# A gated mixture-of-experts block on one core: where logits and transposes stand in TensorE's queue

## The chip, the core and the metric

The kernel runs on one core of a Trainium2 chip. The metric is device microseconds (us) of one execution. Engines are named as in the profile: PE is TensorE's matmul side and PEld its weight load, DVE is VectorE, ACT is ScalarE, POOL is GpSimd, SP is SyncE, whose queue issues DMAs. Each engine works through its own list of instructions in order; they meet at semaphores.

## What is computed

Four sequences of 256 tokens with 256 features each. A first layer adds a learned sparse adjacency to a normalised residual; a second normalises again and adds a mixture of experts and a shared expert. Cut to what matters:

```python
# first layer: sim = (q k^T) / 16, k = 76 largest of each row kept
sparse_mask = (sim >= threshold).astype(sim.dtype)
A = jax.nn.sigmoid(sim) * sparse_mask
A = (A + jnp.swapaxes(A, -1, -2)) * 0.5
x = x + tanh(g_xattn) * ((1 - gamma) * layernorm(x) + gamma * A)
# second layer on h = layernorm(x): 8 experts of width 176, 2 chosen per token; shared expert of width 704
probs = softmax(h @ gate_w.T)
top_w, top_i = top_k(probs, 2);  top_w = top_w / sum(top_w)
moe = sum over experts of combine * ((silu(h @ w_gate) * (h @ w_up)) @ w_down)
shared = ((silu(h @ sw_gate) * (h @ sw_up)) @ sw_down) * sigmoid(h @ shared_gate_w)
x = x + tanh(g_ffn) * (moe + shared)
```

## The kernel before

Everything after the first layer is done sequence by sequence (a **group**, `g` = 0 to 3). The hidden width of all experts and of the shared expert together is cut into 16 chunks of 128 and a tail of 64. Two chunks make a **slot**; a group has nine (`m` = 0 to 8, `s = 9 g + m` in all): slots 0 to 2 hold the shared expert (slot 2 is chunk 4 and the tail), slots 3 to 8 the experts, and slot 8 has one chunk. A product of 32-bit numbers is made of three matmuls, high times high, high times low and low times high.

A slot passes through the engines like this. PE: `gate_up(s)` (L392) computes gate and up of its chunks, 12 matmuls a chunk (gate alone, 6 matmuls, for the tail), each of 128x128 weights against 256 columns. ACT: `silu(s)` (L581). DVE: `hidden(s)` (L811), the product with up, and from slot 3 on first with the routing weights `c_sb`. ACT: `hidden_hi(s)` (L597) copies the high part, POOL: `hidden_lo(s)` (L944) subtracts it for the low part. PE: `down(s)` (L425), 12 matmuls for two chunks. Gate and up have two banks, so `gate_up(s)` waits until `silu(s - 2)` and `hidden(s - 2)` are done (L398 and L399); behind slot 2 it also waits for `tail_lo` (L836), a DVE instruction. The PE's queue is written slot by slot: `gate_up(s)`, then `down(s - 2)`.

Three small pieces stand in this queue too, and all write the bank `misc`:

- `logits(g)` (L370): eight matmuls of 10 or 20 columns in slot 0. DVE's `route_first` (L772) waits for them: it copies them (`lg`, L777 and L779), finds the two largest, and makes their difference `dz` (L784 and L786). ACT turns it with a tanh (`tdz`, L634), which stands ahead of `silu` of slot 0 in ACT's queue; `route_second` (L796) makes the routing weights `comb` from it, ahead of `hidden` of slot 0 on DVE.
- `transpose_comb(g)` (L386): two transposes in slot 2. ACT copies the result out (`copy_cT`, L575) ahead of `silu` of slot 2, and SP spreads it to `c_sb` by a DMA (L275) which `hidden` of slot 3 waits for.
- `transpose_adj(g + 1)` (L353): four transposes in slot 6, of the next sequence's adjacency `adj`, two tiles that DVE makes behind `hidden` of slot 5 (`adjacency`, L700). DVE's `finish_x2` (L744) in slot 7 reads the result.

A fourth, `transpose_y(g + 1)` (L361), stands between `gate_up` and `down` in slot 8. Beside all this DVE finds the largest 76 of each row of the next sequence, in ten rounds spread over the slots (`topk_rounds`, L667). In group 0 ACT and POOL also split the weights that still arrive into high and low parts (`weights_hi` L514, `weights_lo` L937, one piece in each of the first slots).

Of the kernel before, what the change touches and what calls it, by code (L numbers as in the profile page):

```python
# [34 lines left out]
NB, NTOK, D, DC = 4, 256, 256, 64  # L35
# [43 lines left out]
def gu_at(chunk):  # L79
    return place("gu", chunk)  # L80
# [10 lines left out]
def chunks_of(m):  # L91

    if m < SH_CH // 2:
        return 2 * m, 2 * m + 1
    if m < C_SLOT:
        return SH_CH - 1, CHUNKS
    return tuple(c for c in (2 * m - 1, 2 * m) if c < CHUNKS)
# [6 lines left out]
def build(nc, x, qk_in, const, wpack, out):  # L104
# [4 lines left out]
    with ExitStack() as ctx:  # L109
# [3 lines left out]
        def sem(name):  # L113
            return ctx.enter_context(nc.semaphore(name))

        def bank(name):
# [78 lines left out]
        yhi_done, tdz_done, cT_copied, silu_done, hhi_done, whi_done = (sem(n) for n in (  # L195
            "yhi_done", "tdz_done", "cT_copied", "silu_done", "hhi_done", "whi_done"))
# [43 lines left out]
        def high_of_y(b, k):  # L240

            return 2 + k if b == 0 else b + 3

        def low_of_y(b):

            return b + 3
# [54 lines left out]
        def _(pe):  # L301
# [51 lines left out]
            def transpose_adj(b):  # L353
                for c in range(2):
                    pe.wait_ge(adj_done, 2 * b + c + 1)
                    for r in range(2):
                        last = pe.transpose(misc_ps[:, r * NTOK + c * P:r * NTOK + (c + 1) * P],  # L357
                                            adj[:, c, r * P:(r + 1) * P], ident)
                last.then_inc(adjT_ready, 1)

            def transpose_y(b):  # L361
                for r in range(2):
                    pe.wait_ge(y_done, 2 * b + r + 2)
                    for k in range(KD):
                        half = pe.transpose(misc_ps[:, k * NTOK + r * P:k * NTOK + (r + 1) * P],  # L365
                                            y[:, r, k * P:(k + 1) * P], ident)
                        if r == 1:
                            half.then_inc(yT_ready, 1)

            def logits(b):  # L370


                pe.wait_ge(yhi_done, high_of_y(b, 1))
                pe.wait_ge(ylo_done, low_of_y(b))
                pe.wait_ge(gw_split, 2)
                for r in range(2):
                    for k in range(KD):
                        at = slice(k * NTOK + r * P, k * NTOK + (r + 1) * P)
                        base = r * 2 * CW
                        pe.matmul(misc_ps[:, base:base + 2 * CW], yT_hi[:, b, at], gw[:, k, :],  # L380
                                  start=(k == 0), stop=False, skip_group_check=True)
                        last = pe.matmul(misc_ps[:, base:base + CW], yT_lo[:, b, at], gw[:, k, 0:CW],  # L382
                                         start=False, stop=(k == KD - 1), skip_group_check=True)
                last.then_inc(logit_ready, 1)

            def transpose_comb(b):  # L386
                pe.wait_ge(comb_done, b + 1)
                for r in range(2):
                    last = pe.transpose(misc_ps[0:E, r * P:(r + 1) * P], comb[:, r, :], ident)
                last.then_inc(cT_ready, 1)  # L390

            def gate_up(s, between=None):  # L392

                g, m = s // SLOTS, s % SLOTS
                if s == 1:
                    pe.wait_ge(x2_copied, 2)
                if s >= 2:
                    pe.wait_ge(silu_done, s - 1)  # L398
                    pe.wait_ge(t2_done, s - 1)  # L399
                    if (s - 2) % SLOTS == C_SLOT - 1:  # L400
                        pe.wait_ge(tail_lo_done, g + 1)
                for q, c in enumerate(chunks_of(m)):
                    n, col = gu_at(c)
                    if g == 0:
                        pe.wait_ge(whi_done, n + 1)
                        pe.wait_ge(wlo_done, n + 1)
                    banks = (gate_ps, up_ps) if c < CHUNKS else (gate_ps,)
                    for y_part, parts in ((yT_hi, (w_hi, w_lo)), (yT_lo, (w_hi,))):
                        both = [(half, k) for half in range(len(banks)) for k in range(KD)]
                        if s == 0 and q == 0:  # L410
                            both = [(half, k) for k in range(KD) for half in range(len(banks))]
                        for half, k in both:
                            if m == 0 and q == 0 and half == 0:
                                pe.wait_ge(*((yhi_done, high_of_y(g, k)) if y_part is yT_hi else (ylo_done, low_of_y(g))))
                            wk = slice(col + (half * KD + k) * P, col + (half * KD + k + 1) * P)
                            for w in parts:
                                last = pe.matmul(banks[half][s % 2][:, q * NTOK:(q + 1) * NTOK], w[:, wk],  # L417
                                                 y_part[:, g, k * NTOK:(k + 1) * NTOK],
                                                 start=(y_part is yT_hi and k == 0 and w is w_hi),
                                                 stop=(y_part is yT_lo and k == KD - 1))  # L420
                    if q == 0 and between is not None:
                        between()
                last.then_inc(gu_ready, 1)

            def down(s):  # L425
# [72 lines left out]
            first_transpose_y()  # L498
            for s in range(NSLOT):
                g, m = s // SLOTS, s % SLOTS  # L500
                gate_up(s, between={0: lambda: logits(g), 2: lambda: transpose_comb(g)}.get(m))
                if m == 8 and g + 1 < NB:
                    transpose_y(g + 1)
                if s >= 2:
                    down(s - 2)
                if m == 6 and g + 1 < NB:
                    pe.wait_ge(cT_copied, g + 1)
                    transpose_adj(g + 1)
            down(NSLOT - 2)
            down(NSLOT - 1)  # L510

# [528 lines left out]
```

## Time and profile before

| | |
|---|---|
| time, median of 3 runs | 176.95 us (176.14 to 177.49) |
| the profiled execution: its own time | 177.56 us |
| its span | 175.8 us |
| PE busy | 168.8 us, 96% of the span |
| PEld busy | 158.2 us |
| DVE busy | 132.7 us, 75% |
| ACT busy | 75.3 us |
| POOL busy | 84.6 us |

The span is what the trace covers; the execution's own time holds 1.8 us more that lies around it. Matmuls are pipelined and the ends that the profile gives them are modelled, so their durations overlap; the distance from one start to the next tells what a matmul takes of the queue.

### The profile page before, as it was taken

How to read it: one execution, taken by the hardware profiler on the slowest of the kernel's cores; microseconds unless marked ns; L12 is line 12 of the kernel's file. 1: busy time of each engine (PE TensorE's matmuls, PEld its weight loads, DVE VectorE, ACT ScalarE, POOL GpSimd, SP SyncE). 2: the span in 40 equal slices, each digit the busy share in tenths (PEclk: the TensorE clock that was granted, in tenths of full speed). 3: DMA queues.
4: the chain of work that ended last, by engine and by line, in shares of the span. 5: the costliest groups of instructions: out<-in, count | busy, mean ns of one | idle time of the engine just before them, and what ended most of it. 6: DMA issues, size and time to landing. Idle time of an engine off the chain costs nothing.

```text
span 175.8 us, 3615 instructions
## 1 busy us (share of the span) xinstructions
PE 168.8 (96%) x1322; PEld 158.2 (90%) x1322; DVE 132.7 (75%) x439; ACT 75.3 (43%) x140; POOL 84.6 (48%) x92
## 2 busy tenths in 40 slices
PE   7689989999999999999999999999999999999993
PEld 2257558999999999999999999999999999999993
DVE  0799959999998797999979797999777712433451
ACT  3579815775454443432261734322423244223330
POOL 2598929799989242532234405522352124133231
PEclk9955599999999999999999999999999999999999
DMA  4998651612000000011000000210000002010001
GB/s 136 303 402 309 176 194 23 219 23 70 0 2 6 2 0 4 10 20 60 4 0 2 4 0 0 30 44 20 0 6 0 0 4 29 5 62 0 0 0 60
DMA packets 4881, 9.77 MB, mean 56 GB/s; under 512 B 480, under 2 KB 3120, under 8 KB 4864
## 3 DMA queue, kind: packets, MB, share of 16 engines
q1 hardware_dynamic: 4816, 9.47, 18.2%
q8 instruction: 10, 0.16, 0.4%
q0 software_dynamic: 48, 0.08, 0.1%
q14 instruction: 7, 0.06, 0.1%
HBM read 7.98 MB, written 1.05 MB: 51 GB/s over the span
## 4 chain that ended last, share of the span: by engine, by line
PE 90%; DMA 4%; SPq 1%; ACT 1%; DVE 1%; issue 0%; DVEq 0%
PE gate L417 27%; PE up L417 25%; PE down L448 8%; PE down L450 8%; PE down L456 8%; DMA raw<-wpack 4%; PE gate L481 2%; PE sim_ps L313 1%; PE misc L382 1%; PE up L313 1%; PE down L313 1%; PE misc L380 1%; PE misc L365 1%; PE misc L357 1%; PE sim_ps L450 1%; PE sim_ps L456 1%
## 5 line engine op out<-in xcount | busy, mean ns | idle before, releaser
L947 POOL TENSOR_TENSOR h_lo<-h,h_hi 128x512 fp32r<-128x512 f32 (+1 forms) x36 | 42.0, 1168 | 74.8 <-ACT h_hi L607 71.7
L607 ACT ACTIVATE h_hi<-h 128x512 fp32r<-128x512 f32 (+1 forms) x32 | 19.3, 605 | 40.6 <-DVE h L825 34.2
L417 PE MATMUL gate<-yT_hi,w_hi 128*128 128x256 f32 x136 | 35.9, 287 | 0.2
L417 PE MATMUL gate<-yT_hi,w_lo 128*128 128x256 f32 x136 | 34.6, 278 | 0.0
L417 PE MATMUL up<-yT_hi,w_hi 128*128 128x256 f32 x128 | 32.3, 277 | 0.0
L417 PE MATMUL up<-yT_hi,w_lo 128*128 128x256 f32 x128 | 32.3, 276 | 0.0
L448 PE MATMUL down<-w_hi,h_hi 128*128 128x256 f32 x125 | 31.8, 283 | 0.0
L450 PE MATMUL down<-w_lo,h_hi 128*128 128x256 f32 x125 | 31.6, 281 | 0.0
L941 POOL TENSOR_TENSOR w_lo<-raw,w_hi 128x1024 fp32r<-128x1024 f32 (+1 forms) x13 | 29.8, 2298 | 1.7 <-ACT w_hi L517 0.9
L417 PE MATMUL gate<-yT_lo,w_hi 128*128 128x256 f32 x136 | 26.7, 277 | 0.0
L821 DVE TENSOR_TENSOR h<-gate,c_sb 128x512 f32<-128x512 f32 (+1 forms) x24 | 15.4, 641 | 14.8 <-ACT gate L589 14.7
L685 DVE MAX8 top<-work 128x8 f32<-128x256 f32 x70 | 26.1, 414 | 0.2
L417 PEld LDWEIGHTS gate<-yT_hi,w_hi 128*128 128x128 f32 x136 | 25.6, 188 | 0.6 <-issue 0.5
L689 DVE MATCH_REPLACE8 work<-top,work 128x256 f32<-128x256 f32 x64 | 25.7, 409 | 0.0
L417 PEld LDWEIGHTS gate<-yT_hi,w_lo 128*128 128x128 f32 x136 | 25.6, 188 | 0.0
L417 PE MATMUL up<-yT_lo,w_hi 128*128 128x256 f32 x128 | 25.3, 278 | 0.0
L417 PEld LDWEIGHTS up<-yT_hi,w_lo 128*128 128x128 f32 x128 | 24.1, 188 | 0.0
L417 PEld LDWEIGHTS up<-yT_hi,w_hi 128*128 128x128 f32 x128 | 24.0, 188 | 0.0
L589 ACT ACTIVATE gate<-gate 128x512 f32<-128x512 f32 (+1 forms) x24 | 13.1, 546 | 25.3 <-PE up L417 25.2
L450 PEld LDWEIGHTS down<-w_lo,h_hi 128*128 128x128 f32 x125 | 23.5, 188 | 0.0
L448 PEld LDWEIGHTS down<-w_hi,h_hi 128*128 128x128 f32 x125 | 23.5, 188 | 0.0
L417 PEld LDWEIGHTS gate<-yT_lo,w_hi 128*128 128x128 f32 x136 | 20.6, 188 | 0.0
(154 smaller groups left out, 272.7 us busy)
## 6 DMA issues: line engine op xcount, KB each, us to landing
raw<-wpack SPq DMA_DIRECT2D x12, 512.0 KB, 4.4
xs<-x SPq DMA_DIRECT2D x4, 256.0 KB, 8.0
out<-xs SPq DMA_DIRECT2D x8, 128.0 KB, 1.8
c_sb<-cT SPq DMA_DIRECT2D x4, 128.0 KB
raw<-wpack SPq DMA_DIRECT2D x1, 256.0 KB, 3.9
qk_sb<-qk_in SPq DMA_DIRECT2D x1, 192.0 KB, 6.7
qk_sb<-qk_in SPq DMA_DIRECT2D x1, 96.0 KB, 2.5
const_sb<-const POOLq DMA_DIRECT2D x1, 80.0 KB, 3.5
```

What stands on the lines that cost most here:

```text
L313: pe.matmul(sim_bank(b, r), qT[:, i * P:(i + 1) * P], kT[:, b * NTOK:(b + 1) * NTOK], start=True, stop=True).then_inc(sim_ready, 1)
L417: last = pe.matmul(banks[half][s % 2][:, q * NTOK:(q + 1) * NTOK], w[:, wk], y_part[:, g, k * NTOK:(k + 1) * NTOK], start=(y_part is yT_hi ...
L448: pe.matmul(rows_of_sum(r), h_hi[:, s % 3, rows(q, r)], w_hi[:, at:at + D], start=m in (0, C_SLOT) and q == 0 and new_bank, stop=False, sk ...
L450: return pe.matmul(rows_of_sum(r), h_hi[:, s % 3, rows(q, r)], w_lo[:, at:at + D], start=False, stop=chunks[q] == CHUNKS, skip_group_check ...
L456: return pe.matmul(rows_of_sum(r), h_lo[:, s % 3, rows(q, r)], w_hi[:, at:at + D], start=False, stop=m == SLOTS - 1, skip_group_check=True)
L589: act.activation(gate_ps[s % 2][:, 0:cols], gate_ps[s % 2][:, 0:cols], ACT.Silu).then_inc(silu_done, 1)
L607: act.activation(h_hi[:, s % 3, 0:cols], h32[:, s % 2, 0:cols], ACT.Copy).then_inc(hhi_done, 1)
L685: dve.max(top8[:, r, :], source(k, r)).then_inc(topk_step, 1)
L689: dve.match_replace(work[:, r, :], top8[:, r, :], source(k, r), -BIG).then_inc(topk_step, 1)
L821: dve.tensor_tensor(h, gate_ps[s % 2][:, 0:cols].rearrange("p (q n) -> p q n", n=NTOK), c_sb[:, g % 2, None, :].to_broadcast([P, cols // N ...
L941: pool.tensor_tensor(w_lo[:, cols], raw[:, n % RING, 0:w], w_hi[:, cols].bitcast(F32), ALU.subtract).then_inc(wlo_done, 1)
L947: pool.tensor_tensor(h_lo[:, s % 3, 0:cols], h32[:, s % 2, 0:cols], h_hi[:, s % 3, 0:cols].bitcast(F32), ALU.subtract).then_inc(hlo_done, 1)
```

## The change

`gate_up` loses its `between` argument. Logits and the transposes of the routing weights, which were issued after the first chunk of slots 0 and 2, are issued after the second; the transposes of the adjacency, which followed `down(4)` of the group, now come ahead of it. No instruction is added or removed on any engine.

```diff
-            def gate_up(s, between=None):
+            def gate_up(s):
...
-                    if q == 0 and between is not None:
-                        between()
                 last.then_inc(gu_ready, 1)
...
             for s in range(NSLOT):
                 g, m = s // SLOTS, s % SLOTS
-                gate_up(s, between={0: lambda: logits(g), 2: lambda: transpose_comb(g)}.get(m))
+                gate_up(s)
+                if m == 0:
+                    logits(g)
+                if m == 2:
+                    transpose_comb(g)
+                if m == 6 and g + 1 < NB:
+                    pe.wait_ge(cT_copied, g + 1)
+                    transpose_adj(g + 1)
                 if m == 8 and g + 1 < NB:
                     transpose_y(g + 1)
                 if s >= 2:
                     down(s - 2)
-                if m == 6 and g + 1 < NB:
-                    pe.wait_ge(cT_copied, g + 1)
-                    transpose_adj(g + 1)
```

Slot 0 of group 0 in the PE's queue, before. L380 and L382 are the last two matmuls of the logits, L417 is a gate matmul of `gate_up`; in square brackets stand the semaphores that an instruction waits for.

```order
L380 MATMUL misc<-gw,yT_hi 128x20
L382 MATMUL misc<-gw,yT_lo 128x10
L417 MATMUL gate<-yT_hi,w_hi 128x256 [waits wlo_done,whi_done]
L417 MATMUL gate<-yT_hi,w_lo 128x256
L417 MATMUL gate<-yT_hi,w_hi 128x256
```

What follows the logits is the second chunk of the same slot. The same place in the changed kernel:

```order
L380 MATMUL misc<-gw,yT_hi 128x20
L382 MATMUL misc<-gw,yT_lo 128x10
L417 MATMUL gate<-yT_hi,w_hi 128x256 [waits wlo_done,whi_done,x2_copied]
L417 MATMUL gate<-yT_hi,w_lo 128x256
L417 MATMUL gate<-yT_hi,w_hi 128x256
```

Now slot 1 follows (its first matmul waits for `x2_copied`): the logits have moved behind the twelve matmuls of the second chunk. Slot 2 of group 0 in the PE's queue, before; L389 are the transposes of `comb`, L448 is the first matmul of `down(0)`.

```order
L417 MATMUL up<-yT_lo,w_hi 128x256 x2
L389 MATMUL misc<-const_sb,comb 8x128 [waits comb_done]
L389 MATMUL misc<-const_sb,comb 8x128
L417 MATMUL gate<-yT_hi,w_hi 128x256 [waits wlo_done,whi_done]
L417 MATMUL gate<-yT_hi,w_lo 128x256
L417 MATMUL gate<-yT_hi,w_hi 128x256
L417 MATMUL gate<-yT_hi,w_lo 128x256
L417 MATMUL gate<-yT_lo,w_hi 128x256 x2
L448 MATMUL down<-w_hi,h_hi 128x256 [waits whi_done,wlo_done,hhi_done]
```

And in the changed kernel, where `down` has the line L446.

```order
L417 MATMUL gate<-yT_hi,w_lo 128x256
L417 MATMUL gate<-yT_lo,w_hi 128x256 x2
L389 MATMUL misc<-const_sb,comb 8x128 [waits comb_done]
L389 MATMUL misc<-const_sb,comb 8x128
L446 MATMUL down<-w_hi,h_hi 128x256 [waits whi_done,wlo_done,hhi_done]
```

The six gate matmuls of the tail have moved ahead of the transposes. Slot 6 of group 0 in the PE's queue, before; L456 is the end of `down(4)`, L357 are the transposes of the two tiles of `adj`, L417 is `gate_up(7)`.

```order
L456 MATMUL down<-w_hi,h_lo 128x256 [waits hlo_done]
L456 MATMUL down<-w_hi,h_lo 128x256 x3
L357 MATMUL misc<-const_sb,adj 128x128 [waits adj_done,cT_copied]
L357 MATMUL misc<-const_sb,adj 128x128
L357 MATMUL misc<-const_sb,adj 128x128 [waits adj_done]
L357 MATMUL misc<-const_sb,adj 128x128
L417 MATMUL gate<-yT_hi,w_hi 128x256 [waits whi_done,wlo_done,t2_done,silu_done]
```

And in the changed kernel:

```order
L417 MATMUL up<-yT_lo,w_hi 128x256 x2
L357 MATMUL misc<-const_sb,adj 128x128 [waits adj_done,cT_copied]
L357 MATMUL misc<-const_sb,adj 128x128
L357 MATMUL misc<-const_sb,adj 128x128 [waits adj_done]
L357 MATMUL misc<-const_sb,adj 128x128
L446 MATMUL down<-w_hi,h_hi 128x256 [waits whi_done,wlo_done,hhi_done]
```

The four transposes have moved ahead of the twelve matmuls of `down(4)`, to the end of `gate_up(6)`.

## Rows read from the trace of the kernel before

**Rows 1.** The chain that ended last, by engine, from the page.

```profile
PE 90%; DMA 4%; SPq 1%; ACT 1%; DVE 1%; issue 0%; DVEq 0%
```

**Rows 2.** PE's longest wait: total us, times, longest us.

```profile
PE gate L304 <- DMA qk_sb<-qk_in: 2.0, 1, 2.0
```

**Rows 3.** Granted TensorE clock, tenths, in 40 slices of the span.

```profile
PEclk9955599999999999999999999999999999999999
```

**Rows 4.** PE in time, group 0, slots 0 to 4: start us, us, instruction.

```profile
28.56 0.17 PE L380 MATMUL misc<-gw,yT_hi 128*128 128x20 f32 x1
...
33.32 0.39 PE L417 MATMUL up<-yT_lo,w_hi 128*128 128x256 f32 x2
33.74 0.36 PE L417 MATMUL gate<-yT_hi,w_hi 128*128 128x256 f32 x1
...
35.33 0.36 PE L417 MATMUL gate<-yT_hi,w_hi 128*128 128x256 f32 x1
...
37.55 0.29 PE L417 MATMUL gate<-yT_hi,w_hi 128*128 128x256 f32 x1
...
41.72 0.28 PE L417 MATMUL gate<-yT_hi,w_hi 128*128 128x256 f32 x1
```

**Rows 5.** DVE in time, group 0: start us, us, instruction.

```profile
29.84 0.17 DVE L777 COPY lg<-misc 128x20 f32<-128x20 f32 x1
...
30.53 0.89 DVE L784 TENSOR_TENSOR dz<-lmax 128x2 f32<-128x2 f32 x1
...
32.96 0.68 DVE L828 TENSOR_TENSOR h<-silu_sb,up 128x512 f32<-128x512 f32 x1
...
40.94 0.43 DVE L840 TENSOR_TENSOR h_hi<-gate,h_hi 64x256 fp32r<-64x256 f32 x1
```

**Rows 6.** POOL in time, group 0, slot 0: start us, us, instruction.

```profile
26.67 4.72 POOL L941 TENSOR_TENSOR w_lo<-raw,w_hi 128x1024 fp32r<-128x1024 f32 x2 [0.84 <-DVE y L732]
```

**Rows 7.** DVE in time, group 3, slot 0, idle time before in brackets.

```profile
137.38 0.18 DVE L777 COPY lg<-misc 128x20 f32<-128x20 f32 x1 [0.68 <-PE misc L382]
...
138.09 0.16 DVE L784 TENSOR_TENSOR dz<-lmax 128x2 f32<-128x2 f32 x1
```

**Rows 8.** PE in time, group 3: the first matmul of the logits.

```profile
136.40 0.17 PE L380 MATMUL misc<-gw,yT_hi 128*128 128x20 f32 x1
```

**Rows 9.** PE in time, group 0 from slot 6, then group 1 to slot 1.

```profile
49.80 0.28 PE L417 MATMUL gate<-yT_hi,w_hi 128*128 128x256 f32 x1
...
52.54 0.28 PE L448 MATMUL down<-w_hi,h_hi 128*128 128x256 f32 x1
...
53.96 0.60 PE L357 MATMUL misc<-const_sb,adj 128*128 128x128 f32 x4
54.31 0.36 PE L417 MATMUL gate<-yT_hi,w_hi 128*128 128x256 f32 x1
...
57.23 0.28 PE L448 MATMUL down<-w_hi,h_hi 128*128 128x256 f32 x1
...
60.40 0.36 PE L448 MATMUL down<-w_hi,h_hi 128*128 128x256 f32 x1
...
61.90 0.28 PE L417 MATMUL gate<-yT_hi,w_hi 128*128 128x256 f32 x1
...
64.07 0.37 PE L417 MATMUL gate<-yT_hi,w_hi 128*128 128x256 f32 x1
...
66.95 0.28 PE L417 MATMUL gate<-yT_hi,w_hi 128*128 128x256 f32 x1
```

**Rows 10.** DVE in time, groups 0 and 1: both tiles of adj, and an idle time.

```profile
51.92 0.86 DVE L697 SCALAR_TENSOR_TENSOR adj<-sim,top,sim_ps 128x256 f32<-128x256 f32 x2
...
70.52 0.69 DVE L828 TENSOR_TENSOR h<-silu_sb,up 128x512 f32<-128x512 f32 x1 [1.07 <-ACT silu_sb L591]
...
88.10 0.86 DVE L697 SCALAR_TENSOR_TENSOR adj<-sim,top,sim_ps 128x256 f32<-128x256 f32 x2
```

**Rows 11.** PE in time, group 1: the transposes of adj.

```profile
90.52 0.60 PE L357 MATMUL misc<-const_sb,adj 128*128 128x128 f32 x4
```

## The prediction

> **What bounds the kernel now.** I read the page's chain first: 90% of it is PE [rows 1]. Then the list of PE's waits: four in all, the longest 2.0 us for the first load [rows 2], and none once `gate_up` has begun. So PE is not waiting, it is full; a time saved elsewhere is worth nothing, and a change can act in two ways only: by what PE's own instructions take in another order, or by a wait that was hidden and no longer is. Then I read PE's instructions in time and took distances from start to start. The clock is at its full level from the sixth slice on [rows 3].
>
> The unit: from 49.80 to 52.54 stand the 24 matmuls of a `gate_up` behind a `down`: 2.74 us, 0.114 each. The `down` behind it takes 1.42 (to 53.96). The same blocks behind transposes are dearer: `gate_up(7)` takes 2.92 (54.31 to 57.23), a `down` 1.50 (60.40 to 61.90) [rows 9]. The first matmul behind a narrow one is late by about 0.1, and a `gate_up` behind transposes also stays at a slower pace to its end, which a `down` has anyway.
>
> One wait of PE is too short for that list. `gate_up(2)` of group 0 begins at 33.74, though the pair before it, begun at 33.32, would have been through two steps later, at 33.55. It waits 0.19 for DVE's `hidden(0)`: 32.96 + 0.68 = 33.64, and 0.10 until PE starts [rows 4, 5]. So there DVE is the bound, and the logits are what DVE's chain starts from.
>
> **The order on PE.** The eight logits, two and four transposes keep their number and price; what follows them changes.
>
> Slot 6, three times. Before, `down` and `gate_up` around the transposes took 1.42 + 2.92 = 4.34; afterwards the `down` pays, 1.50 + 2.74 = 4.24 [rows 9]. Minus 0.10 each, 0.30 in all.
>
> Slot 2, four times. Before, tail and `down` behind the transposes took 37.55 - 35.33 = 2.22 [rows 4]. Afterwards the six tail matmuls run on at 0.114, 0.68, and the `down` takes 1.50: 2.18. Minus 0.04 each, 0.16 in all.
>
> Slot 0, three times (in group 0 no `down` follows and a gate matmul pays before and after). Second chunk and `down` behind the logits took 66.95 - 64.07 = 2.88; afterwards 12 x 0.114 + 1.50 = 2.87 [rows 9]. Minus 0.01 each, 0.03 in all. I have no row for a `down` behind logits and take the one behind transposes; bounds are 1.42, as if nothing were paid, and 1.50 plus another 0.1, so minus 0.27 to plus 0.27 in all.
>
> Together minus 0.49. The Trainium skill, "TensorE: Matmul & The Clock Gate", section "Step-by-step: what each phase is for", speaks against this gain: the engine pulls a weight load ahead of running matmuls, so the next load is hidden and the place of a block would not matter. By it this term would be 0. The trace shows 2.74 beside 2.92 for the same 24 matmuls, and the rows decide.
>
> **The later logits, group 0.** They start twelve matmuls later: 28.56 + 1.37 = 29.93 [rows 4]. In group 3, where DVE stood waiting, its copy began 137.38 - 136.40 = 0.98 after the first of them [rows 7, 8]: here at 30.91. Before, it began at 29.84, held up by DVE's own work [rows 5]. So 1.07 late, DVE idle in it.
>
> Not all of this arrives. `dz` (L784) began at 30.53 and took 0.89, to 31.42; in group 3 the same instruction took 0.16 [rows 5, 7]. POOL's `w_lo` ran until 26.67 + 4.72 = 31.39 [rows 6]: `dz` ended as soon as it was over. Afterwards `dz` begins at 30.91 + 0.71 (the distance in group 3, 138.09 - 137.38) = 31.62, behind that, and ends at 31.78: 0.36 later than before, not 1.07. I take this. The Trainium skill, "SBUF — State Buffer", section "SBUF: two separate sides", has a rule for it: a DVE instruction with two inputs in SBUF and a GpSimd instruction that reads SBUF exclude each other for a whole instruction. The 0.89 against 0.16 agrees.
>
> Behind `dz` everything hangs in a row: on ACT the tanh, `silu(0)` and a weight piece; on DVE `route_second`, `hidden(0)` and the rounds. `hidden(0)` ends at 34.00, `gate_up(2)` starts at 34.10: PE waits 0.36 more. The earlier `gu_ready` of slot 0 helps nobody, since `silu(0)` stands behind the tanh.
>
> Next along group 0: DVE and PE both run 0.3 to 0.4 late, so a wait between them has its old margin. `gate_up(4)` needs `tail_lo`, 40.94 + 0.43 = 41.37 against 41.72 [rows 4, 5]: 0.35, less 0.10 for the signal, and PE has won 0.04. No new wait, but little cover; every 0.1 more on DVE behind that would cost 0.1. The copy of the transposed routing weights and SP's DMA behind it (with the last weight piece queued behind) come by the tail's 0.68 later; five DVE rounds stand between them and `hidden(3)`. I cost it at nothing; without that cover it is 0.68 at most in each group.
>
> **The earlier transposes of adj.** They need DVE's two tiles. Group 0: tiles done at 51.92 + 0.86 = 52.78, with DVE's lag 53.14, and 0.10 to signal: 53.24 [rows 10]. `gate_up(6)` ended at 52.54, with PE's lag (0.36 less 0.04) 52.86, and the second pair follows 0.2 later (four take 53.96 to 54.31): 53.06 [rows 9]. PE waits 0.18, with `down(4)` queued behind. Before, that `down` stood in front and hid it. In group 1 the tiles are ready at 88.10 + 0.86 = 88.96; `gate_up(6)` ended at 90.52 - 1.42 = 89.10 [rows 10, 11], the second pair is due at 89.30: margin 0.24 after the signal, no wait; group 2 has the same spacing. The bounds for all three: 0 and 0.18 + 2 x 0.18. `finish_x2` gets the transposes earlier, which is worth nothing while PE is full.
>
> **The later logits, groups 1 to 3.** DVE is late by 0.7 in slot 0, but it then stood idle for 1.07 before `hidden` of slot 1 [rows 10], and `gate_up(2)` comes two `down`s later than in group 0. In group 3 there are no rounds. Zero.
>
> **The sum.** +0.36 + 0.18 - 0.49 = +0.05 us, on the profiled execution 177.56 + 0.05 = 177.61. That execution is at the upper end of the three runs; on the median, 176.95, it makes **177.0**. About 1% (1.8 us) is what a measurement of this kernel can tell from no change, and this is far within it.
>
> **The rivals.**
>
> *The waits stay hidden.* Only the order counts: 176.95 - 0.49 = 176.5. For it: waits in the list are few. Against it: `gate_up(2)` waited already, so there is no slack to hide anything in.
>
> *Nothing is given back by `dz`.* If its 0.73 comes from something else and stays, `hidden(0)` is 1.07 late, and the sum is +1.07 + 0.18 - 0.49 = +0.76: 177.7. For it: the cause is read from two ends that meet. Against it: they meet within 0.03, and 0.16 in another group.
>
> *Order is free.* The page on TensorE, above: by rows, +0.36 + 0.18 = +0.54, 177.5. Against it: the blocks in rows 9.
>
> *The clock falls, slower.* In slices three to five the clock was half [rows 3], after PE's wait of 2.0 [rows 2]; if the wait at `gate_up(2)`, 0.19 + 0.36 = 0.55, brought that again for as long (three slices of 4.4 us), half of 13.2 us would be lost: 183.6. It decides from a wait near 2.0 on; mine come to 0.55, 0.9 if two fall together, 1.26 with the second rival. The wait of 0.19 there left the clock full.
>
> **How the numbers follow.** My forecast 0.60; waits hidden 0.16; nothing given back 0.14; order free 0.06; clock 0.04. The forecast alone spans what the runs span, 176.2 to 177.7. The range goes from the fastest run with the first rival, 176.14 - 0.49 = 175.7, to the slowest with the second, 177.49 + 0.76 = 178.2; this holds the third too and leaves out the clock and some scatter. Slower by over 1%: the clock 0.04 and 0.02 of the second rival with a slow run, 0.06. Faster by over 1% needs 1.8, while the order gives 0.49: 0.04 for scatter. Within 1%: 0.90.
>
> **What would show it.** In the profile after: the slot 6 pair at 4.24 instead of 4.34, and tail with `down` at 2.18; DVE's `lg` at 30.9 with a wait for the logits, `dz` at 0.16 and not 0.89; `gate_up(2)` at 34.1; a step of about 0.3 between the second and third transpose of adj in group 0, and none in group 1. It is wrong if `gate_up(4)` or the `down` behind the transposes waits, if `dz` is held again, or if the clock row shows a 5 after slice five.

## The result, and the profile after

The changed kernel takes 177.44 us (median of 22 runs, 176.77 to 178.78); the kernel before, run beside it, 176.77 (22 runs, 176.14 to 178.05). The ratio is 1.0041, 95% interval 1.0024 to 1.0059: slower by 0.7 us, between 0.4 and 1.0. That is within 1%, and inside the range of 175.7 to 178.2. The sum said +0.05, so some 0.6 us are missing from it, and the experiments are about these.

The profiled execution took 177.90 us, its span is 176.1 us (before: 177.56 and 175.8). From the page after: the chain by engine, and the granted TensorE clock in 40 slices; then PE's longest and shortest wait from the list of waits (total us, times, longest us).

```profile
PE 90%; DMA 4%; SPq 1%; ACT 1%; DVE 1%; issue 1%; DVEq 0%
PEclk9975599999999999999999999999999999999998
```

```profile
PE gate L304 <- DMA qk_sb<-qk_in: 2.9, 1, 2.9
...
PE gate L417 <- issue: 0.3, 1, 0.3
```

PE still carries 90% of the chain, as in [rows 1], and the clock stays full behind slice five [rows 3], up to the last slice, in which PE's work ends. New is the last line: a wait at L417, in `gate_up`, where PE had none long enough to be listed. It is `gate_up(2)` of group 0. PE in time there (start us, us, instruction):

```profile
29.73 0.17 PE L380 MATMUL misc<-gw,yT_hi 128*128 128x20 f32 x1
...
33.21 0.40 PE L417 MATMUL up<-yT_lo,w_hi 128*128 128x256 f32 x2
33.91 0.36 PE L417 MATMUL gate<-yT_hi,w_hi 128*128 128x256 f32 x1 [0.30 <-issue]
...
35.40 0.28 PE L417 MATMUL gate<-yT_hi,w_hi 128*128 128x256 f32 x1
...
36.10 0.38 PE L389 MATMUL misc<-const_sb,comb 128*8 128x128 f32 x2
36.24 0.37 PE L446 MATMUL down<-w_hi,h_hi 128*128 128x256 f32 x1
...
37.73 0.28 PE L417 MATMUL gate<-yT_hi,w_hi 128*128 128x256 f32 x1
```

DVE and POOL of the same stretch:

```profile
30.72 0.18 DVE L779 COPY lg<-misc 128x20 f32<-128x20 f32 x1 [1.08 <-PE misc L382]
...
31.41 0.16 DVE L786 TENSOR_TENSOR dz<-lmax 128x2 f32<-128x2 f32 x1
...
33.12 0.68 DVE L830 TENSOR_TENSOR h<-silu_sb,up 128x512 f32<-128x512 f32 x1
```

```profile
26.38 4.73 POOL L943 TENSOR_TENSOR w_lo<-raw,w_hi 128x1024 fp32r<-128x1024 f32 x2 [0.85 <-DVE y L734]
```

These are the lines that answer to [rows 4 to 6]. DVE now idles 1.08 for the logits; `dz` starts at 31.41, behind POOL's end at 26.38 + 4.73 = 31.11, and takes 0.16 instead of 0.89. Because the first layer ends at another time in each execution, distances are what compares. From the first matmul of the logits to `gate_up(2)`: 33.91 - 29.73 = 4.18, before 33.74 - 28.56 = 5.18.

For the rest I use one measure: the **main part** of a trace, from the first matmul of `gate_up(0)` to the start of the last matmul. What lies ahead of it (first layer and loads) moved by 1.7 us from trace to trace, 25.9 to 27.6, and none of the kernels touches it. Each of the three traces of the changed kernel has a longer main part than both of the kernel before, by group (first `gate_up` matmul to that of the next group, the last group to the end):

| trace | group 0 | 1 | 2 | 3 | main part |
|---|---|---|---|---|---|
| before | 34.78 | 36.57 | 36.56 | 37.59 | 145.50 |
| after | 35.27 | 36.60 | 36.60 | 37.63 | 146.10 |
| after, second trace | 35.25 | 36.48 | 36.49 | 37.61 | 145.83 |
| after, third trace | 35.32 | 36.48 | 36.49 | 37.61 | 145.90 |
| predicted change | +0.40 | -0.15 | -0.15 | -0.05 | +0.05 |

Group 0 came out nearly as predicted. What failed is in groups 1 to 3, where -0.35 was forecast and -0.14 to +0.11 is seen.

### The profile page after: what moved, and what is told of

It is laid out like the page before. It is cut to its first block, busy times and chain, and to the rows that moved or that the text cites. A ratio compares the mean times of both kernels' runs of the same rounds, so it can differ in the third digit from the quotient of the medians.

```text
span 176.1 us, 3615 instructions
## 1 busy us (share of the span) xinstructions
PE 166.9 (95%) x1322; PEld 157.2 (89%) x1322; DVE 132.2 (75%) x439; ACT 74.8 (42%) x140; POOL 84.7 (48%) x92
## 4 chain that ended last, share of the span: by engine, by line
PE 90%; DMA 4%; SPq 1%; ACT 1%; DVE 1%; issue 1%; DVEq 0%
PE gate L417 27%; PE up L417 25%; PE down L446 9%; PE down L448 8%; PE down L454 8%; DMA raw<-wpack 4%; PE gate L479 2%; PE sim_ps L313 1%; PE misc L382 1%; PE up L313 1%; PE down L313 1%; PE misc L380 1%; PE misc L357 1%; PE misc L365 1%; PE sim_ps L448 1%; PE sim_ps L454 1%
## 5 line engine op out<-in xcount | busy, mean ns | idle before, releaser
L417 PE MATMUL gate<-yT_hi,w_hi 128*128 128x256 f32 x136 | 35.1, 281 | 0.4 <-issue 0.3
L417 PE MATMUL gate<-yT_hi,w_lo 128*128 128x256 f32 x136 | 34.7, 278 | 0.0
L446 PE MATMUL down<-w_hi,h_hi 128*128 128x256 f32 x125 | 32.6, 289 | 0.0
L417 PE MATMUL up<-yT_hi,w_lo 128*128 128x256 f32 x128 | 32.5, 277 | 0.0
L417 PE MATMUL up<-yT_hi,w_hi 128*128 128x256 f32 x128 | 32.5, 277 | 0.0
L448 PE MATMUL down<-w_lo,h_hi 128*128 128x256 f32 x125 | 31.5, 281 | 0.0
L417 PE MATMUL gate<-yT_lo,w_hi 128*128 128x256 f32 x136 | 26.8, 277 | 0.0
L417 PEld LDWEIGHTS gate<-yT_hi,w_hi 128*128 128x128 f32 x136 | 25.6, 188 | 0.8 <-issue 0.8
L417 PEld LDWEIGHTS gate<-yT_hi,w_lo 128*128 128x128 f32 x136 | 25.6, 188 | 0.0
L417 PE MATMUL up<-yT_lo,w_hi 128*128 128x256 f32 x128 | 25.3, 278 | 0.0
L417 PEld LDWEIGHTS up<-yT_hi,w_hi 128*128 128x128 f32 x128 | 24.1, 188 | 0.0
L417 PEld LDWEIGHTS up<-yT_hi,w_lo 128*128 128x128 f32 x128 | 24.0, 188 | 0.0
L446 PEld LDWEIGHTS down<-w_hi,h_hi 128*128 128x128 f32 x125 | 23.5, 188 | 0.1
L448 PEld LDWEIGHTS down<-w_lo,h_hi 128*128 128x128 f32 x125 | 23.6, 189 | 0.0
L417 PEld LDWEIGHTS gate<-yT_lo,w_hi 128*128 128x128 f32 x136 | 20.7, 188 | 0.0
```

The costliest lines, as they stand in the source:

```text
L446: pe.matmul(rows_of_sum(r), h_hi[:, s % 3, rows(q, r)], w_hi[:, at:at + D], start=m in (0, C_SLOT) and q == 0 and new_bank, stop=False, sk ...
L448: return pe.matmul(rows_of_sum(r), h_hi[:, s % 3, rows(q, r)], w_lo[:, at:at + D], start=False, stop=chunks[q] == CHUNKS, skip_group_check ...
```

## The experiments

Ratios are to the kernel before on the same chip, with the 95% interval. Diffs are against the kernel before, unless said.

**Both kernels again, unchanged.** How far do two traces of one kernel differ?

> The kernel before, unchanged, profiled once more. Theory 'pace by place' (the slower pace of some gate_up blocks, 0.118 us a matmul instead of 0.114, belongs to the order of the program): the same blocks as in the first profile, that is the two chunks of slot 0 in groups 1 to 3 at 1.36 to 1.46 us each, gate_up of slot 7 at 2.91, all other blocks of 24 at 2.74 to 2.75. Theory 'pace by execution' (the pace is set anew in each execution, whatever the order): other blocks are slow this time, for instance the first gate_up of the program at 0.118. Time the same as before, ratio 1.000 within 0.002, by both.

> The changed kernel, unchanged, profiled once more. By 'pace by place' the same blocks are slow as in its first profile: the first two slots of group 0 at 0.118 us a matmul, slot 0 of groups 1 to 3 at 2.83, slot 7 of groups 1 and 2 at 2.83 and of group 0 at 2.73. By 'pace by execution' others. Time by both 1.004 of before (1.002 to 1.006).

Measured: before 0.9987 (0.9955 to 1.0019), main part 145.47; after 1.0033 (1.0005 to 1.0061), main part 145.83. The slowdown repeats. The two traces of before agree within 0.03 in their main part; the two of after differ by 0.27, nearly all of it in groups 1 and 2. So the order on PE has no fixed price, as becomes plain below. (The **pace** of a block, in the expectations, is the time from the start of one of its matmuls to the start of the next.)

**The logits alone, and the transposes of adj alone.**

```diff
 # logits_only
-                gate_up(s, between={0: lambda: logits(g), 2: lambda: transpose_comb(g)}.get(m))
+                gate_up(s, between=(lambda: transpose_comb(g)) if m == 2 else None)
+                if m == 0:
+                    logits(g)
```

> Only the logits stand behind the whole of gate_up; both sets of transposes stand as before. Theory 'waits' (the loss is DVE's later start on the first group's logits): lg begins about 1.1 us later than before, dz takes 0.16, gate_up of slot 2 in group 0 waits about 0.47 instead of 0.19, and the time is 0.2 to 0.4 us over before (ratio 1.001 to 1.0025). Theory 'pace' (the loss is mostly slower gate_up blocks that come with the order behind transposes and downs): GU blocks of slot 0 in groups 1 to 3 at 2.83 instead of 2.73, another 0.3 us, ratio 1.003 to 1.004.

```diff
 # adj_only
                 gate_up(s, between={0: lambda: logits(g), 2: lambda: transpose_comb(g)}.get(m))
+                if m == 6 and g + 1 < NB:
+                    pe.wait_ge(cT_copied, g + 1)
+                    transpose_adj(g + 1)
 ...
                     down(s - 2)
-                if m == 6 and g + 1 < NB:
-                    pe.wait_ge(cT_copied, g + 1)
-                    transpose_adj(g + 1)
```

> Only the transposes of adj stand ahead of down(4); logits and the routing transposes as before. 'Waits': no longer wait at gate_up of slot 2 (0.19 as before), the transposes of group 0 wait 0.05 to 0.2 for the second tile, and gate_up of slot 7 falls from 2.91 to 2.74 in all three groups while down pays 0.08: 0.1 to 0.25 us faster, ratio 0.9985 to 0.9995. 'Pace': gate_up of slot 7 comes to 2.83 and slot 0 of the next group to 0.118 a matmul as well, so the gain is eaten: ratio 1.000 to 1.001.

Measured: logits alone 1.0037 (1.0010 to 1.0064), main part 146.09, +0.59: the loss of the whole change is in this edit. Adj alone 0.9983 (0.9958 to 1.0009), main part 145.30, -0.20: a small gain in the trace, not to be told from nothing in the times. PE of the logits kernel at `gate_up(2)`:

```profile
32.20 0.39 PE L417 MATMUL up<-yT_lo,w_hi 128*128 128x256 f32 x2
33.00 0.36 PE L417 MATMUL gate<-yT_hi,w_hi 128*128 128x256 f32 x1 [0.41 <-issue]
```

and of the adj kernel at the transposes of group 0:

```profile
51.49 0.72 PE L357 MATMUL misc<-const_sb,adj 128*128 128x128 f32 x4
51.99 0.35 PE L448 MATMUL down<-w_hi,h_hi 128*128 128x256 f32 x1
```

In the first, `gate_up(2)` starts 0.69 behind the second matmul of the pair (32.20 + 0.11 = 32.31), where 0.11 would do: a wait of 0.58; before it was 0.19. In the second the four transposes hold the queue for 0.50, against 0.36 where nothing is waited for (53.96 to 54.31 in [rows 9]): the wait predicted at 0.18 is 0.15 here.

**The logits early in group 0 alone.** If the wait at `gate_up(2)` is the loss of group 0, this takes it back.

```diff
 # first_logits_early, against the changed kernel; gate_up has its between again
-                gate_up(s)
-                if m == 0:
+                gate_up(s, between=(lambda: logits(g)) if s == 0 else None)
+                if m == 0 and g >= 1:
                     logits(g)
```

> The changed kernel, but the logits of group 0 stand between the two chunks as before; those of groups 1 to 3 and all transposes stay where the change put them. 'Waits': the longer wait at gate_up of slot 2 in group 0 was all due to these eight matmuls, so the step there falls from 0.58 to 0.70 back to 0.31 to 0.33, and dz takes 0.9 again; 0.25 to 0.4 us faster than the changed kernel, ratio to before 1.0005 to 1.002. 'Pace': what is left over before is slow gate_up blocks behind the logits' down in groups 1 to 3 (about 0.09 each) less the gain in slot 6; if the wait had no part, the time stays at 1.004.

Measured: 1.0005 (0.9975 to 1.0035), group 0 at 34.88, +0.10 instead of +0.47 to +0.54. `gate_up(2)` stands 6.64 behind the first `gate_up` matmul, as in both traces of before (6.63 and 6.64), and not 7.02 to 7.09 as in all four with late logits. So the wait is shown to be worth 0.4. The step to `gate_up(2)` itself is 0.13, not the 0.31 to 0.33 expected: here the blocks ahead of it ran at 0.1178 a matmul and took up the old wait. Groups 1 to 3 stay 0.05 each above before; with the order's -0.35 they would be faster.

**The transposes of the routing weights alone.**

```diff
 # comb_only
-                gate_up(s, between={0: lambda: logits(g), 2: lambda: transpose_comb(g)}.get(m))
+                gate_up(s, between=(lambda: logits(g)) if m == 0 else None)
+                if m == 2:
+                    transpose_comb(g)
```

> Only the transposes of the routing weights stand behind the tail; the rest as before. 'Waits': none added, tail and down 2.18 instead of 2.22 in each group, 0.05 to 0.15 us faster, ratio 0.9990 to 0.9998. 'Pace': the down behind the transposes pays all that the tail saves (0.08 to 0.09), or gate_up of slot 3 turns slow (0.09 each): ratio 1.000 to 1.002.

Measured: 1.0010 (0.9989 to 1.0032), main part 145.31; each group is shorter by about 0.05, for -0.04 predicted. The time does not show it.

**Is it POOL that holds `dz`?** In the kernel before, POOL makes two pieces of 1024 low weights in a row across `dz`; here the second comes one slot later, and so does each that follows.

```diff
 # pool_later
-            for n in range(EARLY):
+            for n in range(EARLY - 1):
 ...
-                if g == 0 and EARLY + m < len(PIECES):
-                    weights_lo(EARLY + m)
+                if g == 0 and EARLY - 1 + m < len(PIECES):
+                    weights_lo(EARLY - 1 + m)
```

> The kernel before, but POOL makes each weight piece from the seventh on one slot later, so that it does only small work while DVE makes dz. 'POOL holds dz': dz takes 0.16 at its old place, hidden of slot 0 in group 0 comes 0.7 us earlier, and gate_up of slot 2 there no longer waits (step 0.12 instead of 0.31): 0.2 us faster, ratio 0.9985 to 0.9992. Rival, dz is slow for another reason: 0.89 stays, the wait stays, ratio 1.000.

DVE and POOL of this kernel, and PE at `gate_up(2)`:

```profile
29.63 0.16 DVE L784 TENSOR_TENSOR dz<-lmax 128x2 f32<-128x2 f32 x1
```

```profile
25.77 2.38 POOL L941 TENSOR_TENSOR w_lo<-raw,w_hi 128x1024 fp32r<-128x1024 f32 x1 [0.84 <-DVE y L732]
```

```profile
32.42 0.39 PE L417 MATMUL up<-yT_lo,w_hi 128*128 128x256 f32 x2
32.65 0.28 PE L417 MATMUL gate<-yT_hi,w_hi 128*128 128x256 f32 x1
```

With POOL's piece over at 28.15, `dz` takes 0.16 at its early place, and `gate_up(2)` follows its pair at once: the wait of 0.19 in the kernel before is gone. The Trainium skill, "SBUF — State Buffer", section "SBUF: two separate sides", has the rule that the prediction used, and this run agrees with it for this piece: 0.16 without it, 0.89 with it [rows 5]. It does not hold for every POOL instruction. In the kernel before, `pick`, a DVE instruction with two inputs in SBUF, took its 0.19 inside one of POOL that reads SBUF:

```profile
32.13 0.19 DVE L793 TENSOR_TENSOR pick<-const_sb,lidf 128x32 f32<-128x32 f32 x1
```

```profile
31.80 0.72 POOL L917 TENSOR_TENSOR ln<-ln,const_sb 128x2 f32<-128x2 f32 x1
```

Yet the kernel with later pieces is slower, 1.0034 (1.0019 to 1.0050), main part 146.03. PE and POOL further on in it, and the last piece in the kernel before:

```profile
56.99 0.64 PE L456 MATMUL down<-w_hi,h_lo 128*128 128x256 f32 x4
58.03 0.36 PE L417 MATMUL gate<-yT_hi,w_hi 128*128 128x256 f32 x1 [0.41 <-POOL w_lo L941]
```

```profile
55.37 1.28 POOL L947 TENSOR_TENSOR h_lo<-h,h_hi 128x512 fp32r<-128x512 f32 x1
56.61 1.27 POOL L941 TENSOR_TENSOR w_lo<-raw,w_hi 128x512 fp32r<-128x512 f32 x1
```

```profile
54.20 1.29 POOL L941 TENSOR_TENSOR w_lo<-raw,w_hi 128x512 fp32r<-128x512 f32 x1
```

The last piece, the low part of the weights of `gate_up(8)`, now stands behind `h_lo` of slot 6 and ends at 57.88, before at 55.49. `gate_up(8)` waits for it: it starts 1.99 behind the first matmul of `down(5)`, in place of 1.42, while the matmuls of `down(5)` itself follow each other without a gap. Slot 8 is longer by another 0.24, with the transposes of `y` at 0.52 instead of 0.36. So group 0 loses 0.81 here for the 0.29 won at `gate_up(2)` and in the blocks behind it.

**Can the gains be had without the losses?** Four kernels: pool_later with adj's transposes moved in groups 1 and 2; the moves of comb, and of adj in groups 1 and 2, with the logits as before; POOL's two pieces both in slot 0, with later ones as before; and these last two together.

```diff
 # adj_pool (with pool_later's edit) and adj_comb: adj
+                if m == 6 and 1 <= g < NB - 1:
+                    pe.wait_ge(cT_copied, g + 1)
+                    transpose_adj(g + 1)
 ...
-                if m == 6 and g + 1 < NB:
+                if m == 6 and g == 0:
 # pool_two
-            for n in range(EARLY):
+            for n in range(EARLY - 1):
 ...
+                if s == 0:
+                    weights_lo(EARLY - 1)
```

> The kernel before with POOL's later pieces and the transposes of adj ahead of down(4) in groups 1 and 2 alone. 'Waits' and order as the earlier runs showed them: 0.2 from the wait at gate_up of slot 2, 0.08 to 0.1 from each of two slots 6, no wait for adj: 0.35 to 0.4 us faster than before, ratio 0.9978 to 0.9982, the fastest of all. 'Pace by execution': blocks elsewhere turn slow and eat 0.1 to 0.3 of it, ratio 0.999 to 1.000.

> The two parts of the change that lost nothing: the routing transposes behind the tail in all groups, the transposes of adj ahead of down(4) in groups 1 and 2 alone; the logits stand between the chunks as before. 'Parts add up': 0.10 from each of two slots 6, 0.02 to 0.04 from each of four slots 2, no new wait: main part of the trace (first gate_up to last matmul) 145.1 to 145.25 instead of 145.47 to 145.50, ratio 0.998 to 0.999. 'Pace by execution': one or more gate_up behind transposes and down at 0.1178 a matmul, 0.1 each: 145.3 to 145.5, ratio 0.999 to 1.000.

> The kernel before, but POOL makes the seventh and the eighth weight piece one after the other in slot 0, and all later ones where they were. As before for dz: 0.16 at its old place, no wait at gate_up of slot 2 in group 0. If the late low parts were all that cost in the run with later pieces, there is no wait of down for h_lo now and the wait of 0.2 is gained: main part 145.25 to 145.3, ratio 0.9985 to 0.9992. If POOL's work then holds something else up, a wait shows at down(1) or at the transposes of y, 0.1 to 0.5, ratio 1.000 to 1.002.

> Both of the above in one kernel. 'Parts add up': 0.2 from the wait, 0.2 from slots 6, 0.1 from slots 2: main part 144.9 to 145.05, ratio 0.9965 to 0.9975, faster than both kernels. 'Pace by execution': 0.1 to 0.3 of this is eaten by slow blocks, ratio 0.998 to 0.999.

Measured:

| kernel | ratio (95% interval) | main part |
|---|---|---|
| adj_pool | 1.0025 (1.0007 to 1.0043) | 146.16 |
| adj_comb | 0.9999 (0.9976 to 1.0021) | 145.60 |
| pool_two | 0.9999 (0.9975 to 1.0022) | 145.35 |
| adj_comb_pool | 1.0016 (0.9987 to 1.0045) | 145.43 |

None beats the kernel before, nor does adj alone, by more than its interval. In adj_comb and adj_comb_pool `gate_up(7)` of groups 1 and 2 ran at 0.1178 a matmul, so that slot 6 gained nothing, and slot 0 of the group behind, from `gate_up(0)` through `gate_up(1)`, took 7.90 instead of 7.79, though its logits stand where they stood. In pool_two the wait at `gate_up(2)` is gone as in pool_later, and a wait in `down(1)` takes its place. PE there, and POOL:

```profile
39.63 0.28 PE L450 MATMUL down<-w_lo,h_hi 128*128 128x256 f32 x1
39.82 0.74 PE L456 MATMUL down<-w_hi,h_lo 128*128 128x256 f32 x4
40.41 0.28 PE L417 MATMUL gate<-yT_hi,w_hi 128*128 128x256 f32 x1
```

```profile
33.75 4.76 POOL L941 TENSOR_TENSOR w_lo<-raw,w_hi 128x1024 fp32r<-128x1024 f32 x2
38.47 1.30 POOL L947 TENSOR_TENSOR h_lo<-h,h_hi 128x512 fp32r<-128x512 f32 x1
```

`h_lo` of slot 1 ends at 39.77, and the block takes 1.60 instead of 1.42: 0.18 is given back of the 0.30 won (0.20 at `gate_up(2)`, 0.10 in the blocks behind it). The main part is 0.12 to 0.15 below the two traces of before, which the times do not show. Neither of the two places tried for POOL's piece is free.

**The changed kernel a third time,** to see how the pace of a block behaves (below).

> The changed kernel, profiled a third time. 'Pace by execution': again another set of gate_up blocks behind narrow matmuls and a down runs at 0.1178 a matmul, and these are the ones behind a down of 1.497 to 1.498, while those behind a down of 1.500 to 1.509 run at 0.1133. 'Pace by place': the same set as in one of the two profiles before, whatever the down takes. Waits in group 0: the step at gate_up of slot 2 0.58 to 0.70, the one in the transposes of adj 0.13 to 0.17.

Measured: 177.06 us in its one execution, beside 176.55 for the kernel before; main part 145.90. As expected, the three `gate_up` behind a `down` of 1.497 or 1.498 ran at 0.1178 a matmul, and none behind a longer one did. But "another set" came only in part: behind narrow matmuls the slow blocks are those of the second trace, and only the first slots of group 0 differ, slow here and quick there.

## Why the prediction was right or wrong

**The later logits of group 0: right.** `lg` was to wait (1.08 seen, 1.07 predicted), `dz` to take 0.16 (0.16), and `gate_up(2)` to come 34.10 - 29.93 = 4.17 behind the first of the logits (4.18 to 4.21 in four traces). It comes 0.38 to 0.46 later against the first matmul of the group than before; predicted 0.36. The kernel with early logits in group 0 shows that this is the loss there, and pool_later that POOL's piece was what held `dz`, whose 0.73 the late logits get back. The rival without this give-back (+0.76) has nearly the right total, 177.7, by a mechanism that the traces refute.

**The earlier transposes of adj: right.** A wait in group 0, none in groups 1 and 2. Predicted 0.18; between the last matmul of `gate_up(6)` and the `down`, PE loses 0.04, 0.22 and 0.20 in the three traces after, 0.15 with adj alone, 0.25 with early logits. The sign named for it, one step of about 0.3 between the second and third transpose, did not come: that step is 0.11, 0.165 and 0.16, and the rest of the loss lies in the steps beside it and, in the second and third trace, 0.05 ahead of the first transpose. It is a matter of how far DVE is ahead: in the first trace after, the transposes start 0.74 behind DVE's first tile, with adj alone 0.64 (51.49 against 50.85). DVE and PE in the first trace after:

```profile
52.08 0.86 DVE L699 SCALAR_TENSOR_TENSOR adj<-sim,top,sim_ps 128x256 f32<-128x256 f32 x2
```

```profile
52.82 0.62 PE L357 MATMUL misc<-const_sb,adj 128*128 128x128 f32 x4
53.22 0.36 PE L446 MATMUL down<-w_hi,h_hi 128*128 128x256 f32 x1
```

That is 0.40 where 0.36 is free; in group 1 it is 0.35 (89.34 to 89.69, below).

**Covers that were costed at nothing: right.** `gate_up(4)` follows its `down` after 1.42 in all traces after, so `tail_lo` is not late, and `hidden` of slot 1 in groups 1 to 3 holds nobody up.

**The order on PE: the step that failed,** -0.49 in the sum. It took one price for a `gate_up` behind a `down`, 2.74, and let the `down` pay for the narrow matmuls ahead of it. The `down` does pay: 1.50 behind logits and transposes, as taken. But the `gate_up` behind that `down`, or the one ahead of the logits, then often runs at the other pace. PE of the first trace after, group 1, slot 0 and then slot 6:

```profile
62.09 0.28 PE L417 MATMUL gate<-yT_hi,w_hi 128*128 128x256 f32 x1
...
64.92 0.18 PE L380 MATMUL misc<-gw,yT_hi 128*128 128x20 f32 x1
...
65.73 0.36 PE L446 MATMUL down<-w_hi,h_hi 128*128 128x256 f32 x1
...
67.23 0.29 PE L417 MATMUL gate<-yT_hi,w_hi 128*128 128x256 f32 x1
...
69.97 0.28 PE L446 MATMUL down<-w_hi,h_hi 128*128 128x256 f32 x1
...
89.34 0.60 PE L357 MATMUL misc<-const_sb,adj 128*128 128x128 f32 x4
89.69 0.36 PE L446 MATMUL down<-w_hi,h_hi 128*128 128x256 f32 x1
...
91.19 0.28 PE L417 MATMUL gate<-yT_hi,w_hi 128*128 128x256 f32 x1
...
94.03 0.28 PE L446 MATMUL down<-w_hi,h_hi 128*128 128x256 f32 x1
```

`gate_up(0)` takes 64.92 - 62.09 = 2.83 and `gate_up(1)` 2.74; `gate_up(7)`, behind the transposes' `down`, takes 94.03 - 91.19 = 2.84. The same places in the second trace after:

```profile
61.37 0.28 PE L417 MATMUL gate<-yT_hi,w_hi 128*128 128x256 f32 x1
...
64.09 0.17 PE L380 MATMUL misc<-gw,yT_hi 128*128 128x20 f32 x1
...
64.90 0.36 PE L446 MATMUL down<-w_hi,h_hi 128*128 128x256 f32 x1
...
66.40 0.28 PE L417 MATMUL gate<-yT_hi,w_hi 128*128 128x256 f32 x1
...
69.23 0.28 PE L446 MATMUL down<-w_hi,h_hi 128*128 128x256 f32 x1
...
88.60 0.60 PE L357 MATMUL misc<-const_sb,adj 128*128 128x128 f32 x4
88.96 0.36 PE L446 MATMUL down<-w_hi,h_hi 128*128 128x256 f32 x1
...
90.46 0.28 PE L417 MATMUL gate<-yT_hi,w_hi 128*128 128x256 f32 x1
...
93.19 0.28 PE L446 MATMUL down<-w_hi,h_hi 128*128 128x256 f32 x1
```

Here `gate_up(0)` is quick (2.72) and `gate_up(1)` slow (2.83), and `gate_up(7)` takes 2.73. By slot:

- Slot 6, `down` and `gate_up`: 4.23 in the second trace after (and in the third, and with adj alone), as predicted 4.24; 4.34 in the first trace after, no gain on [rows 9]'s 4.34. The term is -0.10 or 0, by execution.
- Slot 0, from `gate_up(0)` through `gate_up(1)`: 7.79 before (61.90 to 66.95 and 2.74 behind it, [rows 9]); after 7.88 (62.09 to 69.97) and 7.86 (61.37 to 69.23). That is +0.07 to +0.10 a group, for -0.01 predicted, and the same in the kernel with the logits alone (7.86) and with group 0's logits early (7.89). In groups 1 to 3 of every trace with the logits moved, one of the two blocks was slow; which one differs, their sum hardly.
- Slot 2: tail and `down` 2.19 (35.40 to 36.10 and 36.24 to 37.73, 0.70 + 1.49) for 2.18 predicted. In groups 1 to 3 the gain, taken through the next `gate_up`, is 0.04 to 0.05. In group 0 of the first trace `gate_up(3)` ran slow (2.83), and the term is +0.10 there.

Counted from start of slot to start of slot, for slots 0 and 1, 2 and 3, and 6 to 8 of groups 1 to 3, the first trace gives 3 x 0.095 - 3 x 0.046 - 2 x 0.015 = +0.12, against +0.11 in the table of groups, and the second 3 x 0.070 - 3 x 0.044 - 2 x 0.106 = -0.13, against -0.14. The rule of the Trainium skill that was weighed against this step ("TensorE: Matmul & The Clock Gate", "Step-by-step: what each phase is for": loads are hidden, so places do not matter) came nearer in the total, yet the rows do not agree with it either: a `down` takes 1.50 behind narrow matmuls and 1.42 behind wide ones, and slot 0 is dearer by 0.07 to 0.10 in every trace with the logits moved.

**The total.** Trace by trace the main part grew by 0.60, 0.33 and 0.40; the times say 0.4 to 1.0. Predicted was +0.05: group 0 accounts for about 0.1 of the difference, the order in groups 1 to 3 for 0.2 to 0.5. What the times may hold beyond the traces is not resolved. That the time lies in the range confirms none of the terms: the range, 2.5 us wide, came from the scatter of the runs, and the terms are 0.03 to 0.4. The rivals "waits hidden" and "clock falls" are excluded by the lines above: `gate_up(2)` waited, 0.46 to 0.59 in the three traces, and the clock stayed full.

## What to carry to other kernels

On an engine that is full, moving small work off the front of a block gains little by itself (here 0.04 us in slot 2, and 0.1 in slot 6 in some executions): it pays where somebody waits for that block, and here `gate_up` had no such customer, while the logits had one, DVE's chain to `gate_up(2)`. Before pricing a move, follow the result of the moved piece to the next instruction that was already waiting (0.19 of idle time, too short for the list of waits, was enough to show it). A gain of 0.1 us that rests on one pace in one trace should be looked up in a second trace of the same kernel before it is multiplied by the number of blocks.

## What the runs showed of the hardware

**Two paces of one stream.** At the full granted clock, a `gate_up` of 24 equal matmuls settles at 0.1133 us a matmul or at 0.1178; its second half shows one of these two in all 14 traces. The whole block behind a `down` takes 2.72 to 2.79 or 2.83. The pace goes with a few nanoseconds in the block ahead. Over 14 traces of all kernels, a `down` of 12 behind logits or transposes that took up to 1.498 was followed by a `gate_up` at 0.1178 in 30 of 30 cases, and one that took 1.500 or more (to 1.510) by one that settled at 0.1133 in 69 of 69; the first chunks of slot 0, where the logits follow them, are counted too. Seven cases in which the transposes themselves had waited are left out; there the `down` took 1.492 to 1.496 and the quick pace followed in all. This is a sign, not a cause: what sets those nanoseconds, and why they differ between executions of one kernel, is open and was not tried.
